# Gated feed-forward layer: silu waits for the first of its group's two products alone

**Trace summary.** How to read it: one execution, slowest core, us unless ns; L and a number is a source line. 1 busy time by engine, 2 the same in 40 slices (tenths; PEclk the granted TensorE clock), 3 DMA queues, 4 the chain that set the end, 5 groups by cost and what they waited for, 6 DMA issues and landing times.

```text
span 1711.1 us, 24688 instructions
## 1 busy us (share of the span) xinstructions
PE 1687.7 (99%) x8608; PEld 1420.2 (83%) x8608; DVE 1187.3 (69%) x2026; ACT 1014.0 (59%) x1350; POOL 498.8 (29%) x563
## 2 busy tenths in 40 slices
PE   8999999999999999999999999999999999999998
PEld 6888888888888888888888887888888888888887
DVE  7888878888888988878877875445454454445454
ACT  6977877877877877877877875141414142323231
POOL 5544544543543543543543530000000000000000
PEclk9999999999999999999999999999999999999999
DMA  5555555555555555555555664200000000000000
GB/s 160 131 133 153 136 135 138 136 146 127 137 146 129 134 158 121 131 157 122 131 161 141 144 149 158 99 13 25 1 25 1 25 1 25 1 25 1 25 1 25
DMA packets 76700, 162.75 MB, mean 95 GB/s; under 512 B 28256, under 2 KB 28640, under 8 KB 76576
## 3 DMA queue, kind: packets, MB, share of 16 engines
q1 hardware_dynamic: 67216, 127.98, 30.7%
q10 hardware_dynamic: 8352, 29.50, 5.3%
q0 software_dynamic: 1008, 3.67, 0.5%
HBM read 68.97 MB, written 20.19 MB: 52 GB/s over the span
## 4 chain that ended last, share of the span: by engine, by line
PE 88%; DVE 3%; issue 3%; POOL 2%; ACT 2%; DMA 2%; SPq 0%; ACTq 0%; DVEq 0%; POOLq 0%
PE bank L1157 18%; PE bank L1082 14%; PE pair L1234 13%; PE pair L1235 13%; PE pair L1139 6%; PE pair L1138 6%; PE bank L1171 5%; PE pair L1224 3%; PE bank L1113 3%; PE pair L1225 3%; PE bank L1251 2%; PE bank L1252 2%; DMA Dp<-work 1%; POOL rs L425 1%; DVE hr L896 1%
## 5 line engine op out<-in xcount | busy, mean ns | idle before, releaser
L1234 PE MATMUL pair<-hh,f 128*128 128x512 f32 x1024 | 399.9, 390 | 0.7 <-DVE hl L912 0.2
L1235 PE MATMUL pair<-hl,f 128*128 128x512 f32 x1024 | 399.2, 390 | 0.0
L572 ACT ACTIVATE P<-pair,sh 128x1024 f32<-128x1024 f32 x256 | 285.9, 1117 | 146.0 <-PE pair L1139 137.7
L797 DVE TENSOR_TENSOR Pl<-P,Ph 128x1024 fp32r<-128x1024 f32 x256 | 316.1, 1235 | 76.2 <-ACT Ph L577 74.3
L1157 PE MATMUL bank<-Ph,V 128*128 128x512 f32 x1024 | 363.0, 395 | 4.0 <-ACT work L583 2.4
L622 ACT ACTIVATE hr<-pair,ct 128x512 f32<-128x512 f32 x128 | 88.3, 690 | 357.6 <-PE pair L1235 357.6
L1082 PE MATMUL bank<-w,xh 128*128 128x512 f32 (+1 forms) x1016 | 281.2, 339 | 1.6 <-DVE qk L768 1.2
L577 ACT ACTIVATE Ph<-P 128x1024 fp32r<-128x1024 f32 x256 | 271.7, 1061 | 8.1
L1157 PEld LDWEIGHTS bank<-Ph,V 128*128 128x128 f32 x1024 | 192.8, 188 | 50.9 <-issue 3.1
L425 POOL TENSOR_TENSOR rs<-ss,half 128x8 f32<-128x8 f32 x124 | 227.0, 1831 | 10.4
L1234 PEld LDWEIGHTS pair<-hh,f 128*128 128x128 f32 x1024 | 192.3, 188 | 43.7 <-DVE hl L912 3.5
(11 more groups left out here) (126 smaller groups left out, 2732.4 us busy)
## 6 DMA issues: line engine op xcount, KB each, us to landing
stack<-turned SPq DMA_DIRECT2D x127, 384.0 KB, 5.8
stack<-turned SPq DMA_DIRECT2D x127, 256.0 KB, 5.7
work<-rows SPq DMA_DIRECT2D x128, 128.0 KB, 3.0
raw<-in_h ACTq DMA_DIRECT2D x16, 512.0 KB, 6.3
xr<-in_h ACTq DMA_DIRECT2D x16, 512.0 KB, 5.0
f<-raw ACTq DMA_DIRECT2D x12, 512.0 KB, 5.0
f<-raw SPq DMA_DIRECT2D x10, 512.0 KB, 8.8
xr<-in_x SPq DMA_DIRECT2D x8, 512.0 KB, 8.8
```

The source lines that it names most:

```text
L572: e.activation(M.P[:, i % 2, :], M.SB[i % 2][:, :], ACT.Exp, bias=M.sh[:, h:h + 1]).then_inc(S["exp"])
L797: e.tensor_tensor(M.Pl[:, u % 4, :], M.P[:, u % 2, :], M.Ph[:, u % 4, :].bitcast(f32), ALU.subtract).then_inc(S["pl"])
L1234: e.matmul(ps, w, M.hh[src][:, k, :].bitcast(to), start=k == 0, stop=False)
L1235: d = e.matmul(ps, w, M.hl[src][:, k, :].bitcast(to), start=False, stop=k == KH - 1)
```

**Starting point.**

| what | value |
|---|---|
| median of 3 runs | 1713.06 us (1711.96 to 1713.77) |
| the profiled execution: time / span | 1712.87 us / 1711.1 us |
| PE busy (matmul) | 1687.7 us, 99% of the span |
| DVE busy / ACT busy | 1187.3 us (69%) / 1014.0 us (59%) |
| granted TensorE clock, mean | 0.999 |
| silu (L618), one | 687 ns |
| gate (L896), one | 751 ns |
| high part (L629), one | 625 ns |
| low part (L912), one | 690 ns |

**Reference program.**

```python
h = jax.nn.silu((x @ w1.T) * s1) * ((x @ w2.T) * s2)     # 256 -> 1024
h = gelu((h @ h1.T) * t1)                                # 1024 -> 1024
h = gelu((h @ h2.T) * t2)                                # 1024 -> 1024
out = x + layernorm((h @ w3.T) * s3)                     # 1024 -> 256
```

**Patch.** Silu's wait on `grp` is for one count less, which is the first product of its group; the gelu of the other layers waits as before.

```diff
     def gate(b, n, m):
         u = m % 2
-        q.wait_ge("grp", grp(b, n, m))
         q.wait_ge("cst", 64)
         if n == 0:
+            q.wait_ge("grp", grp(b, n, m) - 1)
             q.wait_ge("ed", 8 * b + m - 1)
             free1(q)
             e.activation(M.gg[:, u, :], M.FB[(2 * m) % 4][:, :], ACT.Silu,
                          scale=M.sc["s1"][:, m:m + 1]).then_inc(S["ea"])
         else:
+            q.wait_ge("grp", grp(b, n, m))
             q.wait_ge("hl", hcount(b, n, m) - 2)
```

**Effect.** About level: a run takes 0.40% less time than it did.

The changed kernel takes 1707.22 us (median of 8 runs, 1705.06 to 1710.19), the kernel before 1713.58 us (8 runs, 1711.96 to 1718.14): a ratio of 0.9960, 95% interval 0.9952 to 0.9969, so 5 to 8 us less. The profiled execution took 1706.31 us, its span is 1704.5 us (1711.1 before).

The account below looks back on a forecast made before the run. TensorE was taken to bound the kernel; removing both stalls gives 3 x 0.1 + 0.3 = 0.6 us a batch, 5 us in eight, perhaps 0.5 us more in the first: 1707.7 us, range 1706.0 to 1710.6.

Parts of the forecast that it names:

- That a group waits for the gate two groups back, and that silu makes this gate late: First feed-forward layer of each batch: a group needs banks freed by that gate, which stands idle 0.60 us for silu.
- The size of that stall: Bank wait at group starts in the first feed-forward layer: about 0.1 us, expected at three groups of a batch.
- That the last chain of the layer holds up the next layer by 0.3 us a batch, and that it moves 0.7 us sooner: Silu, gate, high and low part of the last group delay the next layer's last weight, about 0.2 plus 0.1 us.
- 0.5 us more in the first batch: First batch, where VectorE has other work as well: perhaps 0.5 us of gain beyond the 5 us in eight batches.
- The other side: Early silu holds ScalarE, low parts slip, TensorE waits 0.3 us a batch longer at layer's end: 1715.5 us; slower 0.02.

**Why the prediction was right, and what it sized too small.**

The main cause of the measured outcome: TensorE, which sets the kernel's time, stood still at two kinds of places in each batch for something that hung on silu, and an early silu took both away. One is the wait for a pair of banks, at the start of three of the layer's groups; with a third pair of banks and silu as late as before, the layer took the same 14.53 us as with an early silu, in place of 15.05. The other is the wait of the next layer for its last input, 0.35 us a batch. Between the first matmul of the first gated layer and the last matmul of the kernel the change saved 7.46 us (662.07 to 654.61), against about 6.4 us in the medians (1713.58 to 1707.22, ratio 0.9952 to 0.9969). The mechanism came out as forecast, but that the forecast of 1707.7 us fell within 0.5 us of the median is in part luck: the gain was added up to 5.3 us, where the timelines show 7.46, and it was taken off a median of three runs, 1713.06 us, which is 0.5 less than that of eight.

- **That a group waits for the gate two groups back, and that silu makes this gate late.** Right. With silu early in groups 0 to 5 alone the gated layer went from about 15.05 to 14.53 us and nothing else improved. With silu late and a third pair of banks it took the same 14.53 us: the gate was as late as before, and nobody waited for it any more.
- **The size of that stall: 0.1 us at three groups of a batch, 0.3 us.** This is the term that was too small: the gated layer lost 0.52 us. The place was right, the start of groups 2, 4 and 6, but 0.1 us is little more than the 0.08 by which the matmul that waited runs longer (0.47 us in place of 0.39). Such a stall has two parts, here at the start of group 6 before the change:

```profile
1306.01 0.40 PE L1225 MATMUL pair<-xl,f 128*128 128x512 f32 x1
...
1306.23 0.19 PEld L1224 LDWEIGHTS pair<-xh,f 128*128 128x128 f32 x1 [0.26 <-issue]
1306.26 0.47 PE L1224 MATMUL pair<-xh,f 128*128 128x512 f32 x1
...
1306.57 0.40 PE L1225 MATMUL pair<-xl,f 128*128 128x512 f32 x1
```

  The first matmul starts 0.25 us after the one before it and the next one 0.31 us later, where 0.227 is usual (14.53 us for 64). That is 0.11 us here, one of the smallest; over the 21 such places of batches 1 to 7 it is 0.13 us on average (0.11 to 0.15), so 0.39 us a layer. The other 0.13 us of the 0.52 stands at no single place: from group 3 on, the other matmuls start 0.002 to 0.004 us further apart than after the change. Why is not shown; with the third pair of banks it was gone too.
- **That the last chain of the layer holds up the next layer by 0.3 us a batch, and that it moves 0.7 us sooner.** Right in size: the next layer's first group went from 3.75 to 3.40 us, 0.35 us. The last low part now ends 2.61 us after that group's first matmul, in place of 3.34 to 3.37, and 0.34 us ahead of the weight load that needs it instead of 0.05. The 3.5 us that such loads waited over the run were seven waits of 0.47 to 0.51 us; the first batch has one of 0.60 us, for which the profile names no releaser. Wrong in its head: the prediction began the chain with silu of the last group, but it begins with silu of group 6: starting silu of group 7 early alone changed nothing (ratio 1.0001, 0.9989 to 1.0013), silu of group 6 alone gave 0.24 us a batch, and only both gave all of it, since with group 6 early the late silu of group 7 becomes the next head (its gate then stood idle 0.19 us for it).
- **0.5 us more in the first batch.** It was 0.28: that batch gained 1.18 us, the others 0.9. A wait for banks stays there, at the start of group 6, that silu has no direct part in. In the timeline after, VectorE's queue, then the load that waits:

```profile
1055.12 1.40 DVE L814 TENSOR_TENSOR work<-work 64x512 f32<-64x512 f32 x2
1056.55 0.75 DVE L897 SCALAR_TENSOR_TENSOR hr<-pair,cs,gg 128x512 f32<-128x512 f32 x1
...
1057.41 0.19 PEld L1225 LDWEIGHTS pair<-xh,f 128*128 128x128 f32 x1 [0.44 <-ACT gg L618]
```

  The timeline names silu as the releaser, but the gate ends at 1057.30, 0.11 us ahead of the load, and it started late because 1.40 us of other work stood before it on VectorE.
- **The other side: silu, now sooner, might hold ScalarE when a high part falls due.** It did not cost anything: high parts still follow their silus on ScalarE, and no wait of TensorE for a low part was left at the end of a gated layer. No run measures this by itself.

Silu now reads one bank while TensorE writes another; matmuls beside it keep starting every 0.22 to 0.23 us. The Trainium skill, "PSUM — Partial Sum Buffer", section "Summary: rules for kernel authors", says of reading PSUM while a matmul runs to use a different bank and guard by the bank; the change keeps to it, as its wait is for the product that fills silu's own bank. The trace agrees in so far as nothing slows down; no run here reads the bank that is being written.

The weight loads show a wait best, as a matmul's own busy time hides it: unhindered, a load starts together with the matmul ahead of it, and behind a wait it starts almost with its own (0.03 us ahead of it at the start of groups 2, 4 and 6 before the change, at the same hundredth where the next layer reaches its last input). The Trainium skill, "TensorE: Matmul & The Clock Gate", section "Step-by-step: what each phase is for", says that TensorE pulls weight loads ahead of matmuls in flight; the trace agrees, as the load of 1303.59 us in the profile after starts with the matmul ahead of it and 0.23 us before its own.

**What to carry to other kernels.**

Where an engine waits for several results of another and reads only the first, let it wait for that one alone; it pays when the chain behind it hands back something that the bound engine wants, here a pair of banks and the next layer's input. To size such a stall, compare the period of the whole layer with the number of matmuls times their unhindered interval, and do not go by the longer record of the matmul that waited: here 0.1 us a stall made 0.3 a layer, the starts of the matmuls give 0.13 and 0.39, and the whole period 0.52. A chain that crosses engines follows their queues, so its head may be the last group but one. And where a wait is for banks, a pair that stands idle can remove it as well as earlier work can; here it removed that wait alone, 3.32 us of 7.46 (in seven of the eight batches).

**What the runs showed of the hardware that was not expected.**

A late matmul costs TensorE more than its own delay. In the kernel before, the load at the end of a layer started its matmul 0.20 us later than usual, that matmul took 0.50 us in place of 0.39, and the next one came 0.34 us after it and not 0.23: 0.31 us lost in all, 0.20 of it before the matmul and 0.11 behind it. At the start of groups 2, 4 and 6 the matmul was late by 0.04 to 0.06 us on average, and the next one by another 0.08. At groups 3, 5 and 7 some loads started only 0.09 to 0.12 us ahead of their matmul in place of 0.23, and the matmul behind that one was not late (0.23 us on average). With silu of group 6 alone started early the matmul itself was back at its usual interval of 0.23 us, yet its load started only 0.01 us ahead of it, the next one came after 0.34 us, and the group stayed 0.11 us longer than without a wait (3.51 against 3.40 us).

The part of the kernel before the feed-forward layers, the same code in all seven profiled kernels, ended anywhere from 1042.51 to 1044.99 us, while a batch of the feed-forward part repeated within 0.1 us. So the timelines resolve a gain of a few tenths of a microsecond a batch, a gain that the medians alone hold only to 1.5 to 2 us either way.
